# Tokens by expert in sixteen tiles of 128 slots and four tiles of two 64-slot halves, in place of 23 tiles of 128

## What was changed

The pairs of an expert now fill as many whole tiles of 128 slots as they fill, and what is left over goes into at most one half place of 64 slots or, if more than 64 are left, one more whole tile. There are 16 whole tiles and four tiles of two half places (a whole tile beyond the sixteenth takes both halves of one); the two halves of such a tile have each an expert of their own. Each half then has its own weights, biases and weight column: 64 matmuls in the first product with W1 read in place by a register, 32 in the second with the second half's W2 staged, 16 GELUs on 64 columns, two row-weight copies. A token that has a slot in both halves would be added twice in one indirect DMA, so a mask of equal tokens (SAME) is made once, the rows of a pair tile are multiplied by it and copied, and the second of two equal slots is sent to a spare row. The pair tiles come after tile 14; the last whole tile comes after them. Loops of six are two in place of three.

```diff
@@ -82,9 +82,12 @@
         HID = w1d.shape[3]
         HC8 = HID // P
         PAIRS = 2 * N
-        TILES = PAIRS // P + E - 1
+        HALF = P // 2
+        WHOLE = PAIRS // P
+        TILES = WHOLE + E // 2
+        ENTRIES = WHOLE + E
         HEAD, UNROLL = 3, 6
-        LOOPS = (TILES - HEAD - 1) // UNROLL
+        LOOPS = (WHOLE - HEAD - 1) // UNROLL
         TAIL = HEAD + UNROLL * LOOPS
         ROW = D + E
         token_rows = nc.dram_tensor("token_rows", [N, ROW], U32).ap()
...
@@ -448,6 +459,17 @@
         SCALE_AT = ((1, 4, 8), (2, 5, 8), (2, 5, 8), (2, 5))
         D_BLOCKS = range(21, BLOCKS)
 
+        TILE_AT = [*range(TAIL), *range(WHOLE, TILES), TAIL]
+
+        def is_pair(j):
+
+            return TILE_AT[j] >= WHOLE
+
+        def entries_of(j):
+
+            n = TILE_AT[j]
+            return range(n, n + 1) if n < WHOLE else range(2 * n - WHOLE, 2 * n - WHOLE + 2)
+
         def weight_block(i):
 
             (which, e), half = ORDER[i // 2], i % 2
@@ -577,9 +599,17 @@
                 sp.wait_ge(s_base_used, HT * (h + 1))
                 sp.dma_start(out[h * HT * P:(h + 1) * HT * P, :].rearrange("(t p) d -> p t d", p=P),
                              X[:, h * HT:(h + 1) * HT, :]).then_inc(s_out, 16)
-            with sp.Fori(0, LOOPS) as i:
-                for r in range(UNROLL):
-                    load_tile_weights(UNROLL * i + HEAD + 2 + r, (2 + r) % 3)
+            for j in range(HEAD + 2, TAIL):
+                load_tile_weights(j, j % 3)
+            for j in range(TAIL, TILES):
+                if is_pair(j - 3):
+                    sp.wait_ge(s_dd, j - 2)
+                else:
+                    sp.wait_ge(s_dup, UP_BANKS * (j - 2))
+                n = entries_of(j)[-1]
+                e = sp.value_load(EID[0:1, n:n + 1], min_val=0, max_val=E - 1)
+                src = W2[:, e].rearrange("p c s d -> p (c s d)") if is_pair(j) else W1[:, e].rearrange("p s k n -> p (s k n)")
+                sp.dma_start(W1S[j % 3].rearrange("p s k n -> p (s k n)"), src).then_inc(s_w1s[j % 3], 16)
             sp.wait_ge(s_out, 32)
 
         @block.gpsimd
...
@@ -719,19 +755,23 @@
                     pool.wait_ge(s_xt_ps, j - 1)
                     pool.wait_ge(s_ws, j - 1)
                 pool.indirect_dma_start(XR[:, j % 2], None, token_rows[:, :],
-                                        bass.IndirectOffsetOnAxis(ap=GI[:, j:j + 1], axis=0)
+                                        bass.IndirectOffsetOnAxis(ap=GI[:, TILE_AT[j]:TILE_AT[j] + 1], axis=0)
                                         ).then_inc(s_xr[j % 2], 16)
 
             def add_to_out(j):
 
+                if is_pair(j):
+                    pool.wait_ge(s_yc, j + 1 - TAIL)
                 pool.wait_ge(s_ys, j + 1)
+                if j == TAIL:
+                    pool.wait_ge(s_gi, 3)
                 if j:
                     pool.wait_ge(s_sc, 16 * j)
                 else:
                     pool.wait_ge(s_gi, 2)
                     pool.wait_ge(s_out, 32)
                     pool.wait_ge(s_fill, 16)
-                pool.indirect_dma_start(out[:, :], bass.IndirectOffsetOnAxis(ap=SI[:, j:j + 1], axis=0),
+                pool.indirect_dma_start(out[:, :], bass.IndirectOffsetOnAxis(ap=SI[:, TILE_AT[j]:TILE_AT[j] + 1], axis=0),
                                         YS[:, j % 2], None, compute_op=ALU.add).then_inc(s_sc, 16)
 
             pool.wait_ge(s_rows, 16 * 3)
...
@@ -1070,6 +1110,31 @@
                     nc.scalar.activation(GDL[:, q, 0, hb * 512:(hb + 1) * 512], GD[:, q, hb * 512:(hb + 1) * 512],
                                          ACT.Copy, scale=G_SCALE).then_inc(s_dgh, 1)
 
+            def pair_gelu(j, q, m):
+
+                es = [act.value_load(EID[0:1, n:n + 1], min_val=0, max_val=E - 1) for n in entries_of(j)]
+                act.wait_ge(s_xr[q], 16 * m + 16)
+                act.wait_ge(s_ysa, j - 1)
+                act.wait_ge(s_ys, j - 1)
+                for h, e in enumerate(es):
+                    rows = slice(h * HALF, (h + 1) * HALF)
+                    ins = nc.scalar.activation(WS[rows, q:q + 1], XRG[rows, q, bass.ds(e, 1)], ACT.Copy)
+                ins.then_inc(s_ws, 1)
+                for hb in range(2):
+                    for c in range(4 * hb, 4 * hb + 4):
+                        if c % 2 == 0:
+                            act.wait_ge(s_dadd, UP_BANKS * j + c // 2 + 1)
+                        for h, e in enumerate(es):
+                            x = GD[:, q, c * P + h * HALF:c * P + (h + 1) * HALF]
+                            ins = nc.scalar.activation(x, x, ACT.Gelu, bias=B1D[:, e, c:c + 1],
+                                                       scale=1.0 / (X_SCALE * W_SCALE))
+                    ins.then_inc(s_dg, 1)
+                for hb in range(2):
+                    act.wait_ge(s_dg, 2 * j + hb + 1)
+                    act.wait_ge(s_dd, j - 1)
+                    nc.scalar.activation(GDL[:, q, 0, hb * 512:(hb + 1) * 512], GD[:, q, hb * 512:(hb + 1) * 512],
+                                         ACT.Copy, scale=G_SCALE).then_inc(s_dgh, 1)
+
             def low_out(j, q, first=False):
                 act.wait_ge(s_dd, j + 1)
                 act.wait_ge(s_ws, j + 1)
...
@@ -1567,8 +1635,49 @@
                                               skip_group_check=True)
                 mm.then_inc(s_dd, 1)
 
+            def experts_of(j):
+                return [pe.value_load(EID[0:1, n:n + 1], min_val=0, max_val=E - 1) for n in entries_of(j)]
+
+            def pair_up(j, q, es):
+                pe.wait_ge(s_xt, j + 1)
+                for hb in range(UP_BANKS):
+                    pe.wait_ge(s_dadd, UP_BANKS * j + hb - UP_BANKS + 1)
+                    for c in (2 * hb, 2 * hb + 1):
+                        o = up_bank[hb][:, (c % 2) * 2 * P:(c % 2 + 1) * 2 * P].rearrange("p (s n) -> p s n", s=2)
+                        for h, e in enumerate(es):
+                            cols = slice(h * HALF, (h + 1) * HALF)
+                            for k in range(KC):
+
+                                nc.tensor.matmul(o[:, :, cols], W1[:, e, 0, k, c * P:(c + 1) * P], XT[:, q, k, :, cols],
+                                                 start=(k == 0), stop=False, skip_group_check=True)
+                                mm = nc.tensor.matmul(o[:, 0, cols], W1[:, e, 1, k, c * P:(c + 1) * P], XT[:, q, k, 0, cols],
+                                                      start=False, stop=(k == KC - 1), skip_group_check=True)
+                    mm.then_inc(s_dup, 1)
+
+            def pair_down(j, q, es):
+                pe.wait_ge(s_ys, j - 1)
+                pe.wait_ge(s_w1s[j % 3], 16 * (j // 3) + 16)
+                second = W1S[j % 3].rearrange("p s k n -> p (s k n)").rearrange("p (c s d) -> p c s d", c=HC8, s=2)
+                for hb in range(2):
+                    pe.wait_ge(s_dgl, 2 * j + hb + 1)
+                    for c in range(4 * hb, 4 * hb + 4):
+                        for s in range(2):
+                            for h, w2 in enumerate((W2[:, es[0], c], second[:, c])):
+                                rows = slice(h * HALF, (h + 1) * HALF)
+                                w = w2[:, 0] if s else w2.rearrange("p s d -> p (s d)")
+                                mm = nc.tensor.matmul(bank[6 + q][rows, 0:D if s else 2 * D],
+                                                      GDL[:, q, s, c * P + h * HALF:c * P + (h + 1) * HALF], w,
+                                                      start=(c == 0 and s == 0), stop=(c == HC8 - 1 and s == 1),
+                                                      skip_group_check=True)
+                mm.then_inc(s_dd, 1)
+
             idle_outputs(1)
             transpose_coefficients()
+            pe.wait_ge(s_gi, 2)
+            for j in range(E // 2):
+                mm = nc.tensor.matmul(bank[5][:, j * P:(j + 1) * P], SIF[:, WHOLE + j:WHOLE + j + 1].broadcast_to([P, P]),
+                                      ident[:, :], start=True, stop=True)
+            mm.then_inc(s_inv, 1)
             pe.wait_ge(s_eid, 1)
             transpose_tile(0, 0, 0, first=True)
             for j in range(HEAD):
@@ -1592,15 +1701,37 @@
                     transpose_tile(j + 1, 1 - q, UNROLL // 2 * i + (HEAD + r + 1) // 2)
                     tile_down(j - 1, 1 - q, e_before)
                     e_before = e
-            e_before = expert_of(TAIL - 1)
+            def combine_pair(j):
+
+                pe.wait_ge(s_ys, j + 1)
+                pe.wait_ge(s_gi, 3)
+                if j - 2 >= TAIL:
+                    pe.wait_ge(s_yc, j - 1 - TAIL)
+                nc.tensor.matmul(bank[1][:, j % 2 * D:(j % 2 + 1) * D], SAME[:, j - TAIL], YS[:, j % 2],
+                                 start=True, stop=True).then_inc(s_cb, 1)
+
+            def down_of(j, es):
+                if is_pair(j):
+                    pair_down(j, j % 2, es)
+                else:
```

(135 more changed lines are left out.)

1 line of the change is left out of this document (removed).

## The computation

```python
logits = gelu(x @ rw1) @ rw2
wgt, idx = top_k(softmax(logits), 2)
for e in range(8):
    Ye = gelu(x @ w1[e] + b1[e]) @ w2[e] + b2[e]
    Ce = gelu(b1[e]) @ w2[e] + b2[e]
    for k in range(2):
        mask = idx[..., k] == e
        out += any(mask) * wgt[..., k] * where(mask, Ye, Ce)
```

## The kernel as it stood

| | |
|---|---|
| time, median of 3 runs | 433.06 us (425.52 to 435.3) |
| time of the profiled execution | 425.1 us |
| its span | 423.2 us |
| busy: TensorE, VectorE, ScalarE, GpSimd | 314.0, 307.9, 261.0, 166.4 us |
| GELUs (line 1063), 184 of 128x128 | 57.5 us |
| indirect adds to the output (line 734), 23 | 37.0 us on GpSimd |

### Profiler output for the unedited kernel

How to read it: one execution, slowest core, us unless ns; L and a number is a source line. 1 busy time by engine, 2 the same in 40 slices (tenths; PEclk the granted TensorE clock), 3 DMA queues, 4 the chain that set the end, 5 groups by cost and what they waited for, 6 DMA issues and landing times.

```text
span 423.2 us, 8535 instructions
## 1 busy us (share of the span) xinstructions
PE 314.0 (74%) x2638; PEld 213.3 (50%) x2639; DVE 307.9 (73%) x739; ACT 261.0 (62%) x528; POOL 166.4 (39%) x231
## 2 busy tenths in 40 slices
PE   0065988969999968768473430478999999999981
PEld 0044326736467635445241220364777777777760
DVE  3998898873665556959676679675788878878870
ACT  1745757522585584857778498242777777777770
POOL 3042301541175251432751849400345544444422
PEclk9998898989999998989978585698999999999997
DMA  7953000150077053331313345655477777777532
GB/s 271 388 151 136 3 0 2 50 149 2 0 148 244 14 169 105 107 98 51 101 46 106 105 149 149 230 220 198 144 253 238 242 249 249 247 248 238 154 36 25
DMA packets 28097, 60.43 MB, mean 143 GB/s; under 512 B 4401, under 2 KB 19010, under 8 KB 24866
## 3 DMA queue, kind: packets, MB, share of 16 engines
q1 hardware_dynamic: 21186, 52.64, 36.1%
q0 software_dynamic: 4416, 6.13, 9.0%
q10 hardware_dynamic: 2464, 1.27, 1.2%
HBM read 27.43 MB, written 6.32 MB: 80 GB/s over the span
## 4 chain that ended last, share of the span: by engine, by line
DVE 34%; PE 33%; issue 12%; ACT 12%; DMA 4%; POOL 3%; ACTq 1%; DVEq 0%; POOLq 0%
PE bank L1202 8%; ACT arena L1063 4%; DVE MX L1902 4%; PE bank L1562 4%; PE bank L1544 3%; PE bank L1163 3%; DVE arena L2080 2%; ACT arena L1070 2%; DVE arena L2164 2%; DVE arena L2159 2%; ACT arena L945 2%; PE bank L1565 2%; PE bank L1547 2%; DMA W<-in_ctx_t_dram 2%; DVE stats L1626 2%
## 5 line engine op out<-in xcount | busy, mean ns | idle before, releaser
L1063 ACT ACTIVATE arena<-arena,B1D 128x128 f32<-128x128 f32 x184 | 57.5, 392 | 12.2 <-DVE arena L2159 11.6
L1562 PE MATMUL bank<-arena 128*128 x184 | 62.4, 385 | 1.2 <-DVE arena L2164 1.2
L2159 DVE TENSOR_REDUCE arena<-bank 128x256 f32<-128x512 f32 x92 | 57.3, 680 | 2.6 <-PE bank L1547 2.6
L663 POOL TENSOR_TENSOR arena<-STG,arena 128x256 f16<-128x256 f32 x56 | 37.1, 696 | 41.4 <-ACT arena L835 41.4
L663 POOL TENSOR_TENSOR W<-STG,W 128x256 f16<-128x256 f32 x64 | 41.4, 685 | 28.5 <-ACT W L835 28.5
L1565 PE MATMUL bank<-arena 128*128 x184 | 50.7, 276 | 0.0
L734 POOL DMA_INDIRECT out_dram<-arena,SI x23 | 37.0, 1609 | 30.4 <-DMA out_dram<-arena,SI 22.4
L2164 DVE SCALAR_TENSOR_TENSOR arena<-arena 128x512 f16<-128x512 f32 x46 | 29.8, 689 | 24.9 <-ACT arena L1070 24.9
L721 POOL DMA_INDIRECT arena<-token_rows,GI x23 | 22.8, 992 | 63.3 <-ACT WS L1057 49.6
L1544 PE MATMUL bank<-arena 128*128 128x256 f16 x256 | 44.0, 273 | 1.9 <-DVE arena L2127 1.4
L1547 PE MATMUL bank<-arena 128*128 128x128 f16 x256 | 43.1, 219 | 0.0
(11 more groups left out here) (266 smaller groups left out, 702.2 us busy)
## 6 DMA issues: line engine op xcount, KB each, us to landing
STG<-in_l_w_dram SPq DMA_DIRECT2D x32, 512.0 KB, 3.7
arena<-W SPq DMA_DIRECT2D x16, 1024.0 KB, 4.9
STG<-W SPq DMA_DIRECT2D x7, 1024.0 KB, 5.3
arena<-in_l_w_dram SPq DMA_DIRECT2D x2, 1280.0 KB, 10.9
X<-in_x_dram SPq DMA_DIRECT2D x2, 512.0 KB, 5.6
W<-in_ctx_t_dram ACTq DMA_DIRECT2D x2, 512.0 KB, 10.5
W<-in_ctx_dram SPq DMA_DIRECT2D x1, 1024.0 KB, 16.1
k_parts<-W SPq DMA_DIRECT2D x2, 512.0 KB, 3.3
```

Source lines behind the costliest of these rows:

```text
L663: ins = nc.gpsimd.tensor_tensor(l, src, h, ALU.subtract)
L1063: ins = nc.scalar.activation(x, x, ACT.Gelu, bias=B1D[:, e, c:c + 1], scale=1.0 / (X_SCALE * W_SCALE))
L1562: nc.tensor.matmul(bank[6 + q][:, :], GDL[:, q, 0, c * P:(c + 1) * P], W2[:, e, c].rearrange("p s d -> p (s d)"), start=(c == 0), stop=Fal ...
L2159: v.tensor_reduce(half, o, AX.X, ALU.add).then_inc(s_dadd, 1)
```

## On the chip

Change in run time: +3.9%.

The changed kernel takes 446.09 us (median of 10 runs), the kernel before 431.96 us (median of 10), so it is 14.1 us slower by the medians, where 4 us less had been forecast. Five executions of the kernel before fell in a fast state (425.5 to 431.2 us) and five in a slower one (432.7 to 435.6 us); among the fast executions of both kernels the changed one takes 1.039 of the time before (95% interval 1.0335 to 1.0445), 16.7 us more on the mean. The profiled execution has a span of 444.1 us.

The account below looks back on a forecast made before the run. TensorE was taken as the limit while tiles run, with the wait chain through ScalarE and VectorE leaving no real slack. -16.4 + 10 + 1.3 + 1.3 = -3.8 us, from 433.1 to about 429 us, between 419 and 438.

Parts of the forecast that it names:

- three tiles fewer: Whole tiles: 23 become 20, at 5.46 us each, all on the path, -16.4 us.
- four pair tiles of 8.0 us: Tiles of two 64-slot halves: sixteen GELUs, a second row-weight copy and register load make each 8.0 us; four add +10 us.
- the slot arithmetic: On VectorE: about four more steps of 0.23 us and a longer table of experts, +1.3 us.
- 1.3 us more at the end: At the end the last pair goes through one more product and copy before its scatter, +1.3 us.
- TensorE's share of a pair tile: TensorE's columns for a pair: the same in the first product, at worst double in the second, about 8 us.
- ScalarE's ring: Chain of waits through a tile's ScalarE and VectorE work, from sum of halves to next tile; some 2.5 us longer per pair.
- The way to the other side: Pair tile's 101 matmuls at 0.106 us each: 10.7 us per pair, about 440 us; slower by over 2% had chance 0.15.
- the equality masks: Masks of equal tokens for the pair tiles: they fall into waits for the first gather, adding nothing to the sum.

## Review

### Why the prediction was wrong

The forecast of 429 us was a sum: three tiles fewer, -16.4 us; four pair tiles of 8.0 us, 2.5 us longer than a whole tile each, +10 us; 1.3 us more for the slot arithmetic and 1.3 us more at the end.

**The main cause.** The change made the kernel slower because in the first product of a pair tile TensorE's instruction stream has one register instruction ahead of each of its 64 matmuls, to work out where that expert's next block of W1 lies. With it one matmul starts every 0.125 us; without it, every 0.042 us on average. The first product takes 7.2 to 8.3 us in place of 2.9 us, the four pair tiles together 49.3 us in place of 27.9 us. With W1 read at fixed addresses, always of experts 0 and 1, and all else as changed, the kernel took 424.2 us against 446.09 us, and 0.980 of the kernel before. With the addresses still in registers, but one per half for all blocks (8 register instructions in place of 256), it took 425.04 us. Put alone into the kernel before, reading W1 in place by the register in 20 whole tiles cost 26.9 us.

**Three tiles fewer, -16.4 us: right.** Whole tiles still follow each other at 5.46 us in the middle of the stretch, and three tile steps are gone.

**TensorE's share of a pair tile, "about 8 us" at worst: the step that failed.** The prediction added up the columns that TensorE moves, got about 8 us, and let ScalarE's ring set a pair tile's 8.0 us; TensorE in fact set it, at 12.3 us. Columns were not what limits. Counted so, the estimate was even too careful. With fixed addresses a pair's 32 matmuls of the second product take 2.79 us from the first one's start to the last one's end, although they move 8 x 2 x 768 = 12,288 columns, which one after another at 2.4 GHz is 5.12 us: the two halves, each with 64 weight columns, overlap. In the chain of waits of that run, where a piece starts only with the end of the one before:

```profile
391.74 2.72 PE bank L1668 x32
```

The Trainium skill says so in "TensorEngine Tiling (Array Packing)", section "When to Use Tiling": up to 64 weight columns give a twofold column tiling; this trace agrees, with 2.79 us where 5.12 us would be needed one after another. What was missed is instructions, not columns: 64 addresses per pair that no staged copy holds. The kernel before gave a hint: there the first product reads a staged copy, paid for with a 1 MB transfer per tile, and only the second product uses registers, with one register instruction per two matmuls, which take 0.32 us and hide it. Its price could not be read there, and the prediction put it at nothing.

**The way to the other side that the prediction named came near the truth.** It said that short matmuls with addresses in registers might keep the mean pace of before, 0.106 us, which makes 10.7 us per pair and 440 us in all, inside the chance of 0.15 for slower. It named the right matmuls, but its price was the mean of longer ones, with the register's cost not in it; that 0.106 lies near the 0.125 us measured is luck. The first product's pace was 7.8 us / 64 = 0.12 us on average, and the pair took 12.3 us. Put into the sum, four times 12.3 - 5.46 is +27.4 us on top of the 20 tiles; -16.4 + 27.4 + 1.9 + 0.9, with the last two terms as measured below, is +13.8 us. The medians differ by 14.1 us, the executions that the ratio of 1.039 compares by 16.7 us on the mean.

**The clock made part of it.** In the pair tiles the granted clock was 0.76 on the mean: it fell from 1.00 to 0.50, the lower of the two levels (1.2 GHz), some 3 us into the first slow product, while the matmuls came with gaps, and rose again in the denser work behind. The windows of the first pair (the third number from the end is the granted clock):

```profile
376.00:378.00 2.00, 2.00 (x18) 1.43 (x16) 1.28 (x3) 0.55 (x2) 0.60 (x1) 1.00 1.01 423
...
380.00:382.00 2.00, 2.00 (x17) 1.65 (x16) 0.69 (x1) 1.08 (x5) 1.70 (x2) 0.50 0.17 34
...
386.00:388.00 2.00, 2.00 (x15) 1.21 (x14) 1.18 (x2) 1.31 (x4) 0.00 (x0) 0.99 0.02 4
```

At 0.125 us per start the first product does not care (the pace was the same at either level), but the other work does: the pairs' second products, each partly under the low clock, took 4.66, 3.21 and 3.73 us against 2.79 us, and the last one, at full clock, 2.79 us again. Together with the second product of the tile before the pairs (3.46 us against 2.76) and the transposes and combinations this is some 5 us of the slow pairs; the first products are 19.6 us longer, and 3.5 us go off because TensorE has idle time once it is fast, which leaves the 21.4 us between 49.3 and 27.9 us. With the register instructions gone, the clock stayed at 1.00 through all four pairs; so the fall came with the slow first products and is no second cause. The register instructions alone did not bring it about: in the kernel before with W1 read in place, at the same 0.125 us per start but with 256 and 128 columns, the clock stayed at 1.00.

```profile
340.00:400.00 60.00, 57.65 (x440) 39.51 (x437) 40.01 (x68) 37.50 (x102) 22.20 (x17) 1.00 0.63 188
```

**The ring through ScalarE, forecast 2.5 us longer per pair with its sixteen GELUs: not on the path.** TensorE was slower than the ring through ScalarE. With eight GELUs per pair tile in place of sixteen the kernel took 447.14 us, no less than with sixteen. With the addresses out of the way the ring does limit, but the term was too large: sixteen half-length GELUs take 3.93 us back to back, 0.25 us each, against 2.44 us for eight, and the blocks follow each other every 6.90 us, 1.4 us more than a whole tile's 5.46. Halving their number then gained 3.3 us in all, 0.8 us per pair.

**The smaller terms.** From VectorE's choice mask to the first product of tile 0 it is 24.54 us before and 26.46 us after: +1.9 us where 1.3 was forecast for the slot arithmetic and nothing for the equality masks, which were to fall into the wait for the first tile. They did not: the transposes of the first tile's rows ended at 279.2 us, but VectorE was at the masks and what follows from them until 281.0 us and only then copied those rows.

```profile
278.95 1.13 DVE L2274 TENSOR_SCALAR HV<-bank,SIF 128x128 f32<-128x128 f32 x4 [1.75 <-PE bank L1678]
...
281.00 0.42 DVE L2267 COPY arena<-bank 128x512 f16<-128x512 f16 x1
```

So the masks cost 1.8 us here. What the slot arithmetic costs beside them is not told apart: the other runs with the changed code took 27.4 to 27.7 us over this stretch, and the kernel before with W1 read in place, whose code here is that of before, 26.3 us. From the last tile's first product to the end it is 17.9 us before and 18.8 us after: +0.9 us, against 1.3.

**What the two profiled executions differ by beyond that.** Their spans differ by 20.9 us, more than the medians; the one of the kernel before took 425.1 us, against a median of 431.96 us. 4.5 us of it arises before the choice mask, in code that the change does not touch; other executions with the same untouched code got there between 250.3 and 252.7 us, the kernel before at 250.5, and only the changed one at 255.0. Another 2.5 us lies in tiles 0 to 14, where the granted clock stays at its lower level of 1.2 GHz for longer in the first tiles (6.8 us from 297 us on, against 3.4 us before) and one gather is waited for (0.5 us). Such differences come without the change too: from tile 0 to tile 3 it is 26.4 us in the kernel before and 28.1 us in the changed one, but 29.7 us in the kernel before with W1 read in place only from tile 3 on. The pairs make 11.1 us of it (49.3 us against seven whole tiles' 38.2 us).

### What to carry to other kernels

A matmul whose operand address must be worked out in a register first is bound by the instruction stream where it is short: 0.125 us per start here, with 64, 128 or 256 columns alike. Before splitting a tile into pieces with operands chosen at run time, count the register instructions per microsecond of matmul in the compiled list, not only columns and weight loads. An address that is worked out once and used many times cost nothing measurable (425.04 us against 424.2 us with fixed addresses). In whole tiles the staged copy at a fixed address is worth 26.9 us over 20 tiles; staging W1 for the halves of the pair tiles was not run.

### What the runs showed of the hardware that was not expected

- With fixed addresses, in a stream that alternates 128 and 64 moving columns, the next start came 0.057 us after a matmul of 128 columns and 0.028 us after one of 64, each with a weight load of 128 columns of its own. The Trainium skill ("TensorE: Matmul & The Clock Gate", section "Back-to-back issue gap") gives a floor of about 25 ns per matmul at up to 64 columns, with which this agrees, and about 81 ns for a sustained stream of weight load and matmul at 128 columns, which this trace undercuts.
- After a stretch of long matmuls the first ten or so of a register-addressed first product started as closely as with fixed addresses, some 0.042 us apart on average, and only then fell to 0.125 us; the stream had worked ahead while TensorE was busy: the register instructions' own records stand 0.12 us apart already among these first matmuls. Timeline of the changed kernel's second pair:

```profile
388.06 0.19 PE L1653 MATMUL bank<-arena,W 128*128 128x64 f16 x1
388.09 0.22 PE L1651 MATMUL bank<-arena,W 128*128 128x128 f16 x1
388.14 0.19 PE L1653 MATMUL bank<-arena,W 128*128 128x64 f16 x1
...
388.59 0.23 PE L1651 MATMUL bank<-arena,W 128*128 128x128 f16 x1
388.71 0.20 PE L1653 MATMUL bank<-arena,W 128*128 128x64 f16 x1
388.84 0.23 PE L1651 MATMUL bank<-arena,W 128*128 128x128 f16 x1
```
